# Layer 0's expert-choice search moved from a stage of its own into the rows of the linear attention

**Profile.** One profiled execution on the slowest core, in us unless ns is written; L12 is line 12 of the kernel. 1 busy time (PEld: TensorE's weight loads), 2 busy tenths in 40 slices (PEclk: granted clock), 3 DMA queues, 4 the chain that ended last, 5 costly groups with the idle time before them and its releaser, 6 DMA issues. The chain is left out here.

```text
span 3649.2 us, 56982 instructions
## 1 busy us (share of the span) xinstructions
PE 2464.7 (68%) x19990; PEld 1766.3 (48%) x19990; DVE 2058.7 (56%) x4745; ACT 1356.0 (37%) x2364; POOL 794.2 (22%) x753
## 2 busy tenths in 40 slices
PE   6998941734150588804279999998615296978994
PEld 4655631523050588702245555556613275966773
DVE  5555567255829133354778888883345695452125
ACT  4444410332200023012158888883214332433432
POOL 0000001200057121073042000001354871114200
PEclk9999975766555799557579999999857698987997
DMA  5000000210020246210000000004510003731000
GB/s 174 1 1 0 0 2 15 66 28 3 0 61 31 47 139 204 83 41 5 20 32 17 1 2 1 1 1 136 158 41 26 20 0 106 223 109 41 29 0 28
DMA packets 156420, 172.92 MB, mean 47 GB/s; under 512 B 55333, under 2 KB 125739, under 8 KB 155595
## 3 DMA queue, kind: packets, MB, share of 16 engines
q1 hardware_dynamic: 135322, 127.39, 12.3%
q0 software_dynamic: 20912, 43.22, 3.9%
HBM read 124.61 MB, written 45.94 MB: 47 GB/s over the span
## 5 line engine op out<-in xcount | busy, mean ns | idle before, releaser
L2461 DVE CUSTOM_DVE_ANT_0 decayed_sd<-decayed_sc,decayed_decay 128x512 f32<-128x512 f32 x512 | 331.7, 686 | 85.6 <-PE decayed_sc L2338 85.4
L2416 ACT ACTIVATE decayed_pr<-decayed_sd,decayed_shift 128x512 f32<-128x512 f32 x512 | 339.0, 713 | 49.3 <-DVE decayed_shift L2468 49.0
L2350 PEld LDWEIGHTS decayed_tr<-all_ident,decayed_pr 128*128 128x128 f32 x2048 | 223.6, 140 | 175.2 <-ACT decayed_pr L2416 101.1
L2350 PE MATMUL decayed_tr<-all_ident,decayed_pr 128*128 128x128 f32 x2048 | 276.8, 278 | 11.1 <-ACT decayed_pt L2423 10.8
L460 PE MATMUL experts_up<-experts_xt,experts_w 128*128 128x256 f32 x1140 | 271.1, 384 | 0.0
L460 PEld LDWEIGHTS experts_up<-experts_xt,experts_w 128*128 128x128 f32 x1140 | 210.8, 194 | 24.4
L386 POOL DMA_INDIRECT rows_in<-L_T,all_slot x128 | 149.1, 1165 | 138.1 <-SPq L2265 82.2
L2475 DVE COPY decayed_pt<-decayed_tr 128x512 f32<-128x512 f32 x256 | 173.3, 685 | 2.6 <-PE decayed_tr L2350 2.6
L437 POOL DMA_DIRECT2D rows_out<-experts_y x121 | 87.4, 723 | 363.6 <-DVE experts_y L522 199.8
L694 PEld LDWEIGHTS moe_down<-moe_w,moe_h 128*128 128x128 f32 x1024 | 132.0, 192 | 56.6 <-issue 55.7
L2423 ACT ACTIVATE decayed_pt<-decayed_tr 128x512 f32<-128x512 f32 x256 | 138.2, 591 | 37.0 <-PE decayed_tr L2350 37.0
(11 more groups left out here) (508 smaller groups left out, 5493.6 us busy)
## 6 DMA issues: line engine op xcount, KB each, us to landing
experts_w<-in_L_experts SPq DMA_DIRECT2D x78, 384.0 KB, 3.4
experts_w<-in_L_experts SPq DMA_DIRECT2D x43, 579.0 KB, 4.0
experts_tok<-rows_in SPq DMA_DIRECT2D x121, 128.0 KB, 3.5
rows_out<-experts_y POOLq DMA_DIRECT2D x121, 128.0 KB, 3.5
fir_band<-bands SPq DMA_DIRECT2D x16, 768.0 KB, 7.6
rows_in<-linear_zero SPq DMA_DIRECT2D x43, 128.0 KB, 1.9
experts_w<-in_L_experts SPq DMA_DIRECT2D x8, 514.0 KB, 3.3
experts_b<-in_L_experts_b SPq DMA_DIRECT2D x43, 64.0 KB, 4.3
```

What stands on the lines that cost most here:

```text
L2350: last = pe.transpose(tr[u % TURNED][:, t * P:(t + 1) * P], pr[:, u % RING, t * P:(t + 1) * P], m.ident[:, :])
L2416: act.activation(pr[:, u % RING, :], sd[:, u % RING, :], ACT.Exp, bias=shift[:, u % RING:u % RING + 1]).then_inc(exp_ready, 1)
L2461: dve.tensor_tensor_reduce(out=sd[:, u % RING, :], in0=sc[h][:, :], in1=decay[:, qt, :], scale=1.0, scalar=-3.0e38, op0=ALU.mult, op1=ALU. ...
```

**Starting point.**

- time, median of 3 runs: 3658.37 us (3649.19 to 3660.01)
- the profiled execution: 3650.99 us, span 3649.2 us
- TensorE busy, share of the span: 2464.7 us, 68%
- VectorE busy: 2058.7 us, 56%
- ScalarE busy: 1356.0 us, 37%
- GpSimd busy: 794.2 us, 22%
- mean granted TensorE clock: 0.811

**Reference program.**

```python
xn = _layernorm(x, axis=-1)
# s: linear attention, 16 heads of 64
q, k, v = (src @ W + b for W, b in ((Wq, bq), (Wk, bk), (Wv, bv)))
Q = jax.nn.elu(q) + 1.0
K = jax.nn.elu(k) + 1.0
KV = jnp.einsum('bshd,bshm->bhdm', K, v)
Z = 1.0 / (jnp.einsum('bshd,bhd->bsh', Q, K.sum(axis=1)) + EPS)
o = jnp.einsum('bshd,bhdm,bsh->bshm', Q, KV, Z).reshape(b, s, H * DH)
attn_out = o @ Wo + bo
# f: 8 experts, each takes the 256 tokens with the highest score
scores = jax.nn.softmax(xf @ router_w + router_b, axis=-1)
G, idx = jax.lax.top_k(scores.T, K)          # K = 256
toks = xf[idx]
```

**Modification.** The search becomes a class `Search` whose buffers live around both phases. `begin` (softmax and first proposal) runs on VectorE at the attention's start, ahead of the first `join_q`; the exponential stands first in ScalarE's list. Each row then does two rounds. The count of round `2b` stands between the fourth and the fifth value projection (`u == 12`) and lands in the bank `y`, which is free then; VectorE decides and proposes behind `join_q`. The count of round `2b + 1` stands at `t == TPB`, ahead of the last tile's transposes, and lands in `proj[0]`; VectorE decides and proposes behind the last `divide`. Row 7 has only the first. New waits: TensorE waits for `part_ready` before a count, and for `count_read` before the next row's first projection. The scores are stored to HBM behind SyncE's zero stores of the attention instead of from the choice. All eight rows are written out (no loop), the weights come straight from `m.XNT`, and `xb` and GpSimd's copies go. The choice keeps only its tail.

```diff
+    def begin(self, dve, m):
+        self.link = chained(dve, self.step)
+        link, score, r = self.link, self.score, self.r
...
+        dve.wait_ge(self.exp_out, 1)
...
+        dve.sem_inc(self.score_ready, 1)
+        self.propose(dve)
+
+    def propose(self, dve):
+
+        self.link(dve.tensor_tensor(self.tried[:, :, :], self.found[:, :].unsqueeze(1).to_broadcast([P, self.TRIED, self.E]), self.bits[:, :, :],
+                                    ALU.bitwise_or))
+        for c in range(self.TRIED):
+            self.link(dve.tensor_tensor(self.marks[:, c], self.score[:, :, :], self.over(self.tried[:, c, :].bitcast(F32)), ALU.is_ge))
+        dve.tensor_reduce(self.part[:, :, :], self.marks[:, :, :, :].rearrange("p c t e -> p c e t"), AX, ALU.add).then_inc(self.part_ready, 1)
+
+    def count(self, pe, m, bank, n):
+
+        pe.wait_ge(self.part_ready, n + 1)
+        pe.matmul(bank[:, 0:self.TRIED * self.E], m.ones[:, :], self.part[:, :, :].rearrange("p c e -> p (c e)"), start=True, stop=True).then_inc(self.count_ready, 1)
+
+    def decide(self, dve, bank, n):
+
+        link = self.link
+        dve.wait_ge(self.count_ready, n + 1)
+        dve.tensor_scalar(self.keep[:, :, :], bank[:, 0:self.TRIED * self.E].rearrange("p (c e) -> p c e", c=self.TRIED),
+                          float(self.capacity), None, ALU.is_ge).then_inc(self.count_read, 1)
+        dve.wait_ge(self.count_read, n + 1)
...
+        if n + 1 < self.ROUNDS:
+            self.propose(dve)
...
         def rows(eng, body):
 
-            body(0, 0, False)
-            body(1, 1, False)
-            with eng.Fori(1, NB // 2 - 1) as i:
-                body(i * 2, 0, False)
-                body(i * 2 + 1, 1, False)
-            body(NB - 2, 0, False)
-            body(NB - 1, 1, True)
+            for b in range(NB):
+                body(b, b % 2, b == NB - 1)
...
+            sp.wait_ge(search.score_ready, 1)
...
                 for u in range(16):
+                    if u == 12:
+
+                        reached(pe, y_step, b * 2)
+                        search.count(pe, m, y, 2 * b)
+                    if u == 0 and b > 0:
+
+                        pe.wait_ge(search.count_read, 2 * b)
...
-                    pe.matmul(proj[u % 2][:, :], xb[:, slot, t * P:(t + 1) * P], w[:, c * 512:(c + 1) * 512], start=True, stop=True).then_inc(kv_ps, 1)
+                    pe.matmul(proj[u % 2][:, :], m.XNT[:, b * 512 + t * P:b * 512 + (t + 1) * P], w[:, c * 512:(c + 1) * 512], start=True, stop=True).then_inc(kv_ps, 1)
...
                 for t in range(TPB + 2):
+                    if t == TPB and not last_row:
+
+                        pe.wait_ge(halves, (b + 1) * PHI + 7)
+                        search.count(pe, m, proj[0], 2 * b + 1)
...
                 if not last_row:
                     join_q(b + 1, 1 - slot)
+                search.decide(dve, y, 2 * b)
...
                 for u in range(UNITS):
                     invert(u)
                     divide(u)
+                if not last_row:
+                    search.decide(dve, proj[0], 2 * b + 1)
...
             dve.memset(KV[:, :, :], 0.0).then_inc(preset, 1)
+            search.begin(dve, m)
             join_q(0, 0)
```

More of the change, by code:

```diff
@@ L917, in expert_choice_phase @@
+def expert_choice_phase(nc, phase, m, n_experts, capacity, search):
     E = n_experts
-    ROUNDS = 15
-    TRIED = 3
+    score, found = search.score, search.found
     with Scope(nc, phase) as s:
-        score = s.sb("score", [P, NT, E])
         mark = s.sb("mark", [P, NT, E])
-        marks = s.sb("marks", [P, TRIED, NT, E])
         equal = s.sb("equal", [P, NT, E])
@@ L927, in expert_choice_phase @@
         total = s.sb("total", [P, NT, E])
-        r = s.sb("r", [P, NT])
-        part = s.sb("part", [P, TRIED, E])
+        part = s.sb("part", [P, E])
         room = s.sb("room", [P, E])
-        found, added = (s.sb(x, [P, E], I32) for x in ("found", "added"))
-        bits, tried, keep = (s.sb(x, [P, TRIED, E], I32) for x in ("bits", "tried", "keep"))
         count = s.banks("count", 1)[0]
@@ L961, in _ @@
             act.activation(which_t[:, :, :, :], turned[:, :].rearrange("p (a c b) -> p a c b", a=2, c=2), ACT.Copy).then_inc(turned_out, 1)
[L963 to L967, removed]
         @block.tensor
         def _(pe):
-            with pe.Fori(0, ROUNDS + 1) as i:
-                pe.wait_ge(part_ready, i + 1)
-                pe.matmul(count[:, 0:TRIED * E], m.ones[:, :], part[:, :, :].rearrange("p c e -> p (c e)"), start=True, stop=True).then_inc(count_ready, 1)
+            pe.wait_ge(part_ready, 1)
+            pe.matmul(count[:, 0:E], m.ones[:, :], part[:, :], start=True, stop=True).then_inc(count_ready, 1)
             pe.matmul(prefix[:, 0:NT * E], m.before[:, :], flat(equal), start=True, stop=True)
@@ L1002, in _ @@
         def _(dve):
[L1003 to L1034, removed]
             link = chained(dve, last_step)
@@ L1038, in _ @@
             link(dve.tensor_tensor(mark[:, :, :], score[:, :, :], over(found[:, :].bitcast(F32)), ALU.is_gt))
-            dve.tensor_reduce(part[:, 0, :], mark[:, :, :].rearrange("p t e -> p e t"), AX, ALU.add).then_inc(part_ready, 1)
-            dve.wait_ge(count_ready, ROUNDS + 2)
+            dve.tensor_reduce(part[:, :], mark[:, :, :].rearrange("p t e -> p e t"), AX, ALU.add).then_inc(part_ready, 1)
+            dve.wait_ge(count_ready, 2)
             link(dve.tensor_scalar(room[:, :], count[:, 0:E], -1.0, float(capacity), ALU.mult, ALU.add))
@@ L1220, in _, with linear_attention_phase @@
             sp.wait_ge(loaded, 16 * len(pairs))
-def linear_attention_phase(nc, phase, m, d, out, before):
+def linear_attention_phase(nc, phase, m, d, out, before, search):
     PAIRS, DH = 8, 64
@@ L1285, in _ @@
             sp.wait_ge(zeroed, 16 * (blocks_of_slots(12) + NT * P // SLOTS))
+            sp.wait_ge(search.score_ready, 1)
+            sp.dma_start(m.xn_rows[:, P:P + search.E].rearrange("(t p) e -> p t e", p=P), search.score[:, :, :]).then_inc(search.stored, 16)
+            sp.wait_ge(search.stored, 16)
         @block.gpsimd
@@ L1407, in body @@
                         act.activation(feat[:, t % 2, c * 4:(c + 1) * 4, :], turned[:, :].rearrange("p (a n) -> p a n", n=P), ACT.Copy).then_inc(feat_ready, 1)
+            act.wait_ge(search.exp_in, 1)
+            act.activation(search.score[:, :, :], search.score[:, :, :], ACT.Exp).then_inc(search.exp_out, 1)
             act.wait_ge(preset, 2)
@@ L2831, in build_layers @@
         m.router_bias = bias0[:, :]
-        linear_attention_phase(nc, "linear", m, d, m.S, lambda loads: layer_norm_phase(
-            nc, "norm0", m, m.X, m.XNT, m.S, router=d["L0_router"], n_experts=8, loads=loads, stored=m.xn_rows))
-        expert_choice_phase(nc, "choice", m, 8, BATCH * SEQ // 16)
+        with Scope(nc, "search") as a:
+            search = Search(a, 8, BATCH * SEQ // 16)
+            linear_attention_phase(nc, "linear", m, d, m.S, lambda loads: layer_norm_phase(
+                nc, "norm0", m, m.X, m.XNT, m.S, router=d["L0_router"], n_experts=8, loads=loads, stored=m.xn_rows), search)
+            expert_choice_phase(nc, "choice", m, 8, BATCH * SEQ // 16, search)
         with Scope(nc, "L0") as a:
```

50 lines of the change are left out of this document (32 added, 18 removed).

**Outcome.** Run time went down by 2.2%.

The changed kernel takes 3576.33 us (median of 4 runs, 3574.1 to 3584.36). The kernel before, beside it on the same chip, takes 3659.19 (4 runs, 3649.19 to 3664.03). The ratio is 0.9777 [0.9756, 0.9797]. The profiled execution of the changed kernel took 3574.1 us. The forecast was 3574, range 3562 to 3588, and its cases that end faster than before held 0.97 of the chances.

A forecast was written before the change was run, and what follows sets the result against it. A chain of stages: TensorE at full clock sets the attention's pace, VectorE's search rounds the choice's. 78.96 + 3.7 + 1.0 - 3.5 = 80.2 us saved, giving 3570.8 (profiled) or 3578.2 (median); forecast 3574, range 3562 to 3588.

The forecast's parts named there:

- Removed, 78.96 us: In the choice, softmax and 15 search rounds ahead of `equal` leave the path, saving 78.96 us.
- both rounds at 0: In each attention row, VectorE's two waits hide a 3.90 us round each, adding 0; room 3.2 and 1.3 us.
- Counts, 3.5 us: On TensorE in the attention, fifteen counts at 0.23 us each add 3.5 us; bounds 0 and 9.3.
- The bound of 0.62: Upper price in us of one TensorE count, read in the choice at a clock of 0.50; 9.3 us for fifteen.
- Loop written out, 3.7 us: In the attention, four looped rows each lose 0.93 us when written out, saving 3.7 us; `xb` and copies save nothing.
- Start, 0: At the attention's start, the first join slips by up to 2.2 us but costs 0; bounds -1.0 and +2.2.
- Clock in the tail, -1 us: In the choice's tail, three products start before the clock falls, halving a 2.60 us wait: 1 us saved, bounds -1.5 and 0.
- The sum: Over the whole kernel, 80.2 us saved: 3570.8 from the profiled execution, 3578.2 from the median, forecast 3574 between.
- Dearer counts: Rival on TensorE in the attention: counts and hand-overs cost 8 us more, giving 3582; chance 0.13.
- The second round doesn't fit: Rival in the wait before `y`: VectorE late by up to 3.90 us in 7 rows, 3592 to 3598; chance 0.07.
- Only the holes count: Rival: written-out rows and tail clock give nothing (+4.7), start costs up to 2.2, giving 3579 to 3581; chance 0.08.
- The clock falls inside the attention: Rival: new waits drop TensorE to 1.2 GHz in the attention, above 3669; chance 0.02, shared with other slower causes.

The follow-up runs named there:

- e4: The changed kernel with the sum of every proposal done twice, 1.54 us more VectorE work in each hole; 3593.27 us, ratio 0.9813.
- e3: The changed kernel with each row's second round put behind the addition of `y` instead of ahead of it; 3619.4 us, ratio 0.9876.
- e1: The kernel before with only the attention's loop written out and `xb` removed, the search left in the choice; 3685.62 us, ratio 1.0074.
- e2: The changed kernel with each of the 15 counts' products issued three times; 3594.2 us, ratio 0.9813.
- e5: The changed kernel with 13 unused products on TensorE in the choice's tail, to hold the clock; 3580.89 us, ratio 0.9776.
- e7: The kernel of e6 with five unused products on TensorE in what is left of the tail; 3575.64 us, ratio 0.9753.
- p2: The changed kernel with 184 spare semaphore increments on TensorE in the choice's tail; 3616.72 us, ratio 0.9866.
- e6: The changed kernel with the first part of the choice's tail, up to the final mark, moved into row 7's idle places; 3572.4 us, ratio 0.9751.

**Why the prediction was right, point by point.**

- **Removed, 78.96 us, and both rounds at 0.** As predicted. The proposal of the first hole was to end at about 91.5 and ended at 92.56, the second round was to end at 112.2 and ended at 113.29: the row began some 0.9 us later, and a round took 4.20 us for 3.90. The rooms were given as 3.2 and 1.3 us and read 2.97 and 1.26; e4 used up the second exactly, and e3 showed what the cover is worth, 30.2 us.
- **Counts, 3.5 us.** The rows of e1, without counts, are 55.65 apart, those of the changed kernel 56.05: 0.40 for two, 0.20 each, 3.0 for fifteen. That is a little under the 0.23 taken from the output product. e2's added ones cost 0.22. The estimate from the Trainium skill ("TensorE: Matmul & The Clock Gate", Part 2, the back-to-back issue gap), 0.16, is lower than both. The bound of 0.62 was far too careful, because it came from a stretch at the low clock.
- **Loop written out, 3.7 us.** Right in size: e1's rows are all 55.65 apart. But the step says too that `xb` and its copies "ran far ahead and save nothing". In e1 the first addition of `y` comes 69.28 us behind the start of the last clearing (42.98 to 112.26), in before 70.77 (42.74 to 113.51), so 1.49 us were saved there as well. It lies in the query projections at the start: from 48.49 us on, before takes 4.76 us for six passes, where four take 2.28 in e1. Why is not shown.
- **Start, 0.** It came out at +0.4, from two terms that nearly cancel. In the changed kernel the distance is 71.59 us (42.96 to 114.55), of which 0.40 is counts; against e1 the search at the start costs 1.9, near the bound of 2.2 and not 0, and 1.49 was saved as above. The mechanism was the one named, but its later steps were cut off too early:

```profile
50.78 0.69 ACT L1388 ACTIVATE linear_expo<-linear_proj,linear_bq 128x512 f32<-128x512 f32 x1 [2.17 <-DVE linear_Q L1433]
```

  ScalarE waited 2.17 us for the late join. TensorE's next product waited in its turn, which the step had ruled out:

```profile
52.10 5.70 PE L1308 MATMUL linear_proj<-all_XNT,linear_wq 128*128 128x512 f32 x8 [2.31 <-ACT linear_relu L1389]
```

  Its eight products take 5.70 us, 0.71 each, where four take 2.28 (0.57) at full clock. The clock was granted at 0.89 over these 16 us, and at 1.00 in before and in e1. By the stretches of 2 us in them it was at its low level (0.50) from about 53.6 to 57 us, behind TensorE's wait of 2.31 us. At full clock the eight would take 4.6 us, so that this fall is worth about 1.1 of the 1.9 us (an estimate from these rows).
- **Clock in the tail, -1 us.** This step failed. The wait stayed at 2.60 us:

```profile
501.53 0.60 PE L1017 MATMUL choice_count<-choice_part,all_ones 128*128 128x8 f32 x2 [3.35 <-DVE choice_part L1050]
```

  The step took the fall from the kernel before, at about 503, and put the products ahead of it. In the changed kernel the mean over 499 to 505 is 0.65, full for 1.8 of the 6 us: the clock now fell at about 500.8, before the first product. A point of time at which a clock falls, read from one kernel, doesn't carry over to a change of it. e5 and e7 show that even a warm tail gives 0.1 to 1.9 us.
- **The sum.** 80.2 us were forecast against the profiled execution, of which 79.2 at `equal`, all but the tail's term. Measured there: 79.20. That the counts cost 0.5 less paid for nearly all of the start's 0.4 and of the 0.2 by which the attention began later. At the end 76.9 are left of the span. The 2.3 us go in later stages, mainly the scan, 119.95 for 117.53 us at a clock of 0.80 for 0.83. The medians differ by 82.9, since the profiled execution of before was one of its quick ones, which the forecast between the two sums allowed for. That the median came within 2.3 us of 3574 is in part luck: against the profiled execution the sum was 3.3 us too good (3570.8 for 3574.1), against the median 1.9 too poor (3578.2 for 3576.33).
- **The rivals.** *Dearer counts* falls by 0.20 us and by e2. *The second round doesn't fit* falls by the 1.26 us wait behind it (its own figures don't agree: the heading ends at 3598, the sum in full at 3601). *Only the holes count* was right in the tail, where nothing was gained, and in 0.4 of the 2.2 us at the start, and wrong in the rows; 3579 to 3581 is not far from what was measured. *The clock falls inside the attention* falls by 1.00 in the row; the clock did fall at the attention's start, for some 3.4 us, which the prediction didn't see and which cost about one. What none of them held is the largest risk that the case had. Had the changed kernel's scan started at e1's place against the instruction blocks, the result would have been about 3600 (an estimate: p2's 3616.72 less the 16 us that its spare instructions take in the tail), some 24 us up and outside the range; p2's four executions, so corrected, lie between 3587 and 3621. The prediction was right on its own steps, and lucky on one that it didn't have.

**What to carry to other kernels.**

Work that is moved into a wait is free as long as a wait is still to be read behind it; count the room in the rows first, and check the start and the last round, where the cover is not the same. Small products between large ones cost what their passes cost at the clock of that place, so price them from a stretch at that clock. A change that adds or removes instructions shifts every loop behind it on that engine: when a stage that wasn't touched gets longer, compare its instruction packets and its waits on "issue", over more than one execution, before looking for a cause in the edit, and compare two versions stage by stage, since 8 us of e6's gain were given back more than 2000 us later.

**What was not expected of the hardware.**

- The place of TensorE's 1597-instruction loop in its list is worth 43 to 49 us of a profile (6 fetches or 25, "issue" waits, clock 0.80 to 0.83 or 0.62 to 0.63), and less in some executions (e1: 3666.07 to 3715.2); and 20 spare instructions ahead of it made the kernel 1.2% slower.
- Increments of a semaphore on TensorE aren't free: 184 of them took 25.8 us, 0.14 each, and held up VectorE by 16.4.
- Two engines' elementwise work side by side settled into one of two patterns, 191 or 199 us for the same stage.
- The clock fell some 2.6 us behind the attention's last product in the changed kernel (498.2 to about 500.8), and some 4.6 us behind it in before (498.4 to about 503), though the same products stand ahead of it. At the attention's start it fell for some 3.4 us behind a wait of 2.31 us in the changed kernel, and not at all in before.
- The kernel with the best time is e6 (0.9751), though its interval overlaps that of the changed kernel (0.9777); it would be some 8 us better with the causal stage in its other pattern, an estimate from the two profiles.
